# Third expert gate on GpSimd, and token Square, a gate and statistics steps placed elsewhere

## The edit

Per slot: ScalarE's Square of a strip's centred tokens moves from the head of the next slot to the end of this one, between the spreading of the values and the second exponential. The variance becomes one VectorE reduction over 65 columns (the 65th holds C times epsilon), and the factor of 1/C moves into the scale of a later copy. Gate 4's product goes from VectorE to GpSimd, with a copy by ScalarE. Gate 6's matmul goes ahead of the last transposes of the probabilities, and its copy ahead of theirs. VectorE adds the input before gate 7's product. On GpSimd the statistics steps of a batch item go behind `shift(j, 3)`. For the first item these steps, and its first normalisation, go to VectorE.

```diff
-ON_POOL = (2, 6)
+ON_POOL = (2, 4, 6)
-        xc2 = sb("xc2", [P, ROWS, C])
+        xc2 = sb("xc2", [P, ROWS, C + 1])
-        g_copy = sb("g_copy", [P, 2, BANK])
+        g_copy = sb("g_copy", [P, len(ON_POOL), BANK])
-        gate_done = sem("gate_done", MIXES)
+        gate_done = [sem(f"gate_done{n}", MIXES // 2) for n in range(2)]
...
 # TensorE, slot
                 if mixing:
                     experts(j - 3, 1)
+                if mixing:
+                    gates(j - 3, 6)
                 if attending:
                     turn_probs(j, 3, work)
                 if mixing:
                     gates(j - 3, 5)
-                    gates(j - 3, 6)
...
 # ScalarE
-                A(t_rout[:, :], B_E[:, :], ACT.Copy).then_inc(tt_ready.sem, 1)
+                A(t_rout[:, :], B_E[:, :], ACT.Copy, scale=float(C) ** 0.5).then_inc(tt_ready.sem, 1)
...
 # ScalarE, slot
-                if routing_on:
-                    square(j - 2)
...
                     copy_probs(j, 2)
+                if mixing:
+                    copy_gates(j - 3, 4)
                 if routing_on:
                     gate_exp(j - 2)
...
+                if mixing:
+                    copy_gates(j - 3, 6)
                 if attending:
                     copy_probs(j, 3)
-                if mixing:
-                    copy_gates(j - 3, 6)
...
                     spread_values(j + 1, 1 - p)
+                if outputting:
+                    square(j - 1)
+                if projecting:
                     exps(j + 1, 1)
...
 # VectorE
-                V.tensor_reduce(B_E[:, LN_AT + ROWS:LN_AT + 2 * ROWS], xc2[:, :, :], AX.X, ALU.add).then_inc(lvar.sem, 1)
-                dve.wait_ge(lvar.sem, lvar.at(g, 1))
-                V.tensor_scalar(ln[:, 2, :], B_E[:, LN_AT + ROWS:LN_AT + 2 * ROWS], 1.0 / C, LN_T_EPS, ALU.mult,
-                                ALU.add).then_inc(lvar.sem, 1)
+                V.tensor_reduce(ln[:, 2, :], xc2[:, :, :], AX.X, ALU.add).then_inc(lvar.sem, 1)
...
 # VectorE, first_statistics: variances, deviations, scaled_means, and
+                V.tensor_tensor(xn[:, :, :], xt[:, 0:4, :], rstd[:, 0:1, :].broadcast_to([P, 4, H]),
+                                ALU.mult).then_inc(xn_ready.sem, 1)
...
+                V.tensor_tensor(xn[:, :, :], xn[:, :, :], m_rstd[:, 0:1, :].broadcast_to([P, 4, H]),
+                                ALU.subtract).then_inc(xn_ready.sem, 1)
                 prepare_weights()
...
 # VectorE, slot
                     gate(j - 3, 1 - p, 3)
-                    gate(j - 3, 1 - p, 4)
...
                     maxima(j + 1, 0)
+                if outputting:
+                    add_input(j - 1, 1 - p)
                 if mixing:
                     gate(j - 3, 1 - p, 7)
                 if outputting:
-                    add_input(j - 1, 1 - p)
                     token_mean(j - 1, 1 - p)
...
 # GpSimd, slot
+                if attending:
+                    shift(j, 2)
+                    shift(j, 3)
+                if work.step == PLANES:
+                    variances(work.batch)
                 if work.step == SCALES:
                     deviations(work.batch)
                     scaled_means(work.batch)
-                if attending:
-                    shift(j, 2)
-                    shift(j, 3)
...
-                if work.step == PLANES:
-                    variances(work.batch)
                 if mixing:
+                    gate(j - 3, 1 - p, 4)
                     gate(j - 3, 1 - p, 6)
...
-            pipeline(pool, slot, add_planes, lambda batch: None, first_means)
+            pipeline(pool, slot, add_planes, lambda batch: None, lambda batch: None)
```

More of the change, by code:

```diff
@@ L212, in build @@
         xc2_ready = sem("xc2_ready")
-        lvar = sem("lvar", 2)
+        lvar = sem("lvar")
         lrstd = sem("lrstd")
@@ L515, in gates @@
                     pe.wait_ge(tg_dve.sem, tg_dve.at(g, ON_DVE.index(u - 2) + 1))
-                mm(B_GATE[u % 2][:, :], gate_sel16[:, u, :], g_t[:, :], start=True, stop=True).then_inc(gate_done.sem, 1)
+                mm(B_GATE[u % 2][:, :], gate_sel16[:, u, :], g_t[:, :], start=True, stop=True
+                   ).then_inc(gate_done[u % 2].sem, 1)
             def experts(g, pair):
@@ L682, in square @@
                 act.wait_ge(xc_ready.sem, xc_ready.at(g, 1))
-                A(xc2[:, :, :], xc[:, :, :], ACT.Square).then_inc(xc2_ready.sem, 1)
+                A(xc2[:, :, 0:C], xc[:, :, :], ACT.Square).then_inc(xc2_ready.sem, 1)
             def copy_tokens(g):
@@ L706, in copy_gates @@
             def copy_gates(g, u):
-                act.wait_ge(gate_done.sem, gate_done.at(g, u + 1))
-                A(g_copy[:, ON_POOL.index(u) % 2, :], B_G[:, :], ACT.Copy).then_inc(g_copied.sem, 1)
+                act.wait_ge(gate_done[u % 2].sem, gate_done[u % 2].at(g, u // 2 + 1))
+                A(g_copy[:, ON_POOL.index(u), :], B_G[:, :], ACT.Copy).then_inc(g_copied.sem, 1)
             def copy_result(g):
@@ L799, in prepare_weights @@
                                            in1=b_exp_all[:, :], op0=ALU.mult, op1=ALU.add).then_inc(set_dve.sem, 1)
+                V.memset(xc2[:, :, C:C + 1], C * LN_T_EPS).then_inc(set_dve.sem, 1)
                 dve.wait_ge(set_dve.sem, SET_DVE)
@@ L832, in first_statistics @@
                 total_planes(batch)
-                turn_root(batch)
+                dve.wait_ge(totals.sem, totals.at(batch, 2))
+                V.tensor_scalar(st[:, 2, :], st[:, 0, :], 1.0 / C, None, ALU.mult).then_inc(variance.sem, 1)
+                dve.wait_ge(variance.sem, variance.at(batch, 1))
+                V.tensor_tensor(st[:, 3, :], st[:, 2, :], st[:, 0, :], ALU.mult).then_inc(variance.sem, 1)
+                dve.wait_ge(variance.sem, variance.at(batch, 2))
+                V.tensor_tensor(st[:, 3, :], st[:, 1, :], st[:, 3, :], ALU.subtract).then_inc(variance.sem, 1)
@@ new lines, in first_statistics @@
+                dve.wait_ge(variance.sem, variance.at(batch, 3))
+                V.tensor_scalar(st[:, 4, :], st[:, 3, :], 0.0, 1.0 / C, ALU.max, ALU.mult).then_inc(variance.sem, 1)
+                dve.wait_ge(variance.sem, variance.at(batch, 4))
+                V.tensor_scalar(st[:, 4, :], st[:, 4, :], LN_C_EPS, None, ALU.add).then_inc(variance.sem, 1)
+                turn_root(batch)
+                r_std = rstd[:, batch % 2, :]
+                half, v = (st[:, n, :] for n in (3, 4))
+                dve.wait_ge(root_turned.sem, root_turned.at(batch, 1))
@@ new lines, in first_statistics @@
+                V.tensor_tensor(half, v, r_std, ALU.mult).then_inc(newton.sem, 1)
+                dve.wait_ge(newton.sem, newton.at(batch, 1))
+                V.tensor_tensor(half, half, r_std, ALU.mult).then_inc(newton.sem, 1)
+                dve.wait_ge(newton.sem, newton.at(batch, 2))
+                V.tensor_scalar(half, half, -0.5, 1.5, ALU.mult, ALU.add).then_inc(newton.sem, 1)
+                dve.wait_ge(newton.sem, newton.at(batch, 3))
+                V.tensor_tensor(r_std, r_std, half, ALU.mult).then_inc(rstd_ready.sem, 1)
@@ new lines, in first_statistics @@
+                dve.wait_ge(rstd_ready.sem, rstd_ready.at(batch, 1))
+                V.tensor_tensor(m_rstd[:, batch % 2, :], st[:, 2, :], r_std, ALU.mult).then_inc(mr_ready.sem, 1)
+                V.tensor_tensor(xn[:, :, :], xt[:, 0:4, :], rstd[:, 0:1, :].broadcast_to([P, 4, H]),
+                                ALU.mult).then_inc(xn_ready.sem, 1)
+                dve.wait_ge(mr_ready.sem, mr_ready.at(batch, 1))
+                dve.wait_ge(xn_ready.sem, xn_ready.at(0, 1))
+                V.tensor_tensor(xn[:, :, :], xn[:, :, :], m_rstd[:, 0:1, :].broadcast_to([P, 4, H]),
+                                ALU.subtract).then_inc(xn_ready.sem, 1)
@@ L948, in gate @@
             def gate(g, p, u):
-                dve.wait_ge(gate_done.sem, gate_done.at(g, u + 1))
+                dve.wait_ge(gate_done[u % 2].sem, gate_done[u % 2].at(g, u // 2 + 1))
                 if u == 0:
@@ L1069, in normalise_input @@
                 par = (g % (2 * STRIPS)) // STRIPS
+                pool.wait_ge(mr_ready.sem, mr_ready.at(g // STRIPS, 1))
                 pool.wait_ge(qkv_done.sem, qkv_done.at(g))
@@ L1091, in scale_tokens @@
             def scale_tokens(g):
-                pool.wait_ge(lvar.sem, lvar.at(g, 2))
+                pool.wait_ge(lvar.sem, lvar.at(g, 1))
                 G.tensor_tensor(ln[:, 3, :], ln[:, 2, :], mhalf[:, 0:ROWS], ALU.pow).then_inc(lrstd.sem, 1)
@@ L1102, in gate @@
                 pool.wait_ge(y_done.sem, y_done.at(g, max(u - TG + 1, 0)))
-                G.tensor_tensor(t_g[:, u % TG, :], t_t[:, p, u % 2, :], g_copy[:, n % 2, :],
+                G.tensor_tensor(t_g[:, u % TG, :], t_t[:, p, u % 2, :], g_copy[:, n, :],
                                 ALU.mult).then_inc(tg_pool.sem, 1)
@@ L1132, in slot @@
                     centre_tokens(j - 1, 1 - p)
[L1134 to L1138, removed]
```

(4 more changed lines are left out.)

## What the kernel has to compute

```python
# x is (4, 64, 128, 128) f32
x = x + attention(_ln_c(x), ...)          # 8x8 windows, 4 heads of 16, relative bias, projection
t = _to_tokens(x)                         # (4, 16384, 64)
n = _ln_t(t)                              # (t - mean) / sqrt(var + 1e-5) over the 64 channels
p = softmax(n @ router_w + router_b)
top_p, top_i = top_k(p, 2);  top_p = top_p / sum(top_p)
e = einsum('bnd,edc->bnec', n, expert_w) + expert_b     # 8 experts
t = t + sum_k top_p[k] * e[top_i[k]]
x = _from_tokens(t, x)
```

## Where the time went without the edit

| what | value |
|---|---|
| time, median of 3 (lowest to highest) | 1330.58 us (1327.98 to 1331.97) |
| the profiled execution: time, span | 1329.41 us, 1327.6 us |
| TensorE matmul busy | 1185.1 us (89%) |
| VectorE busy | 1102.0 us (83%) |
| GpSimd busy | 1012.0 us (76%) |
| ScalarE busy | 890.9 us (67%) |
| from 660 to 760 us: PE, DVE, ACT, POOL busy | 94.08, 85.53, 68.69, 76.03 us of 100 |

### One profiled run, no edit

One profiled execution on the slowest core, in us unless ns is written; L12 is line 12 of the kernel. 1 busy time (PEld: TensorE's weight loads), 2 busy tenths in 40 slices (PEclk: granted clock), 3 DMA queues, 4 the chain that ended last, 5 costly groups with the idle time before them and its releaser, 6 DMA issues.

```text
span 1327.6 us, 47504 instructions
## 1 busy us (share of the span) xinstructions
PE 1185.1 (89%) x19715; PEld 736.6 (55%) x19840; DVE 1102.0 (83%) x2362; ACT 890.9 (67%) x1679; POOL 1012.0 (76%) x873
## 2 busy tenths in 40 slices
PE   4579999998999999999899999999899999999975
PEld 3455655554565665555556556655555555556541
DVE  5458898898888889898888888989888888888874
ACT  5357777767666777767666777776667666766642
POOL 6467888878777888888777788887877777777652
PEclk8589999999999999999999999999999999999998
DMA  6012333322222233322222323331222222222221
GB/s 197 1 36 64 88 90 81 79 63 60 53 62 75 69 90 90 80 63 59 65 49 64 90 74 86 90 83 44 59 67 51 61 63 63 55 56 66 60 67 40
DMA packets 95621, 91.42 MB, mean 69 GB/s; under 512 B 26928, under 2 KB 62384, under 8 KB 95408
## 3 DMA queue, kind: packets, MB, share of 16 engines
q1 hardware_dynamic: 95408, 88.37, 26.3%
HBM read 35.90 MB, written 17.83 MB: 40 GB/s over the span
## 4 chain that ended last, share of the span: by engine, by line
PE 33%; ACT 25%; POOL 22%; DVE 13%; issue 7%; DMA 0%; POOLq 0%; SPq 0%; DVEq 0%; ACTq 0%
PE bank_y L527 9%; POOL t_g L1103 6%; PE bank_t L424 6%; ACT prob L671 6%; POOL prob L1081 5%; PE bank_s L409 5%; ACT v_bd L666 5%; POOL ln L1093 4%; DVE bank_e L877 3%; PE bank_g L516 3%; PE bank_s L383 3%; ACT y_out L713 3%; POOL t_n L1095 3%; ACT xc L683 3%; ACT g_copy L708 2%
## 5 line engine op out<-in xcount | busy, mean ns | idle before, releaser
L1103 POOL TENSOR_TENSOR t_g<-t_t,g_copy 128x512 f32<-128x512 f32 x128 | 165.1, 1290 | 184.7 <-ACT g_copy L708 184.4
L527 PE MATMUL bank_y<-t_g,w_exp 128*64 128x512 f32 x1024 | 263.9, 613 | 9.6 <-DVE t_g L953 4.5
L1081 POOL TENSOR_TENSOR prob<-prob,mx 128x512 f32<-128x512 f32 x256 | 261.5, 1042 | 13.8 <-DVE mx L845 13.2
L671 ACT ACTIVATE prob<-prob 128x512 f32<-128x512 f32 x256 | 162.9, 636 | 144.9 <-POOL prob L1081 143.3
L675 ACT ACTIVATE prob_t<-bank_t 128x512 f32<-128x512 f32 x256 | 153.7, 600 | 94.5 <-PE bank_t L424 94.4
L838 DVE TENSOR_TENSOR prob<-bank_s,rel 128x1024 f32<-128x1024 f32 x128 | 155.9, 1218 | 42.0 <-PE bank_s L409 42.0
L953 DVE TENSOR_TENSOR t_g<-t_t,bank_p 128x512 f32<-128x512 f32 x256 | 173.8, 679 | 8.4 <-PE bank_p L516 4.5
L424 PEld LDWEIGHTS bank_t<-idn,prob 128*128 128x128 f32 x1024 | 108.9, 142 | 123.7 <-issue 70.6
L424 PE MATMUL bank_t<-idn,prob 128*128 128x128 f32 x1024 | 168.6, 288 | 5.6 <-ACT prob_t L675 3.1
L845 DVE TENSOR_REDUCE mx<-prob 128x16 f32<-128x1024 f32 x128 | 154.8, 1209 | 0.1
L1093 POOL TENSOR_TENSOR ln<-ln,mhalf 128x8 f32<-128x8 f32 x64 | 105.5, 1649 | 64.3 <-DVE ln L879 64.3
(11 more groups left out here) (110 smaller groups left out, 2323.8 us busy)
## 6 DMA issues: line engine op xcount, KB each, us to landing
t_t<-t_rout SPq DMA_DIRECT2D x256, 128.0 KB, 2.4
x_in<-in_x SPq DMA_DIRECT2D x68, 256.0 KB, 3.3
r_b<-recip_rows SPq DMA_DIRECT2D x64, 256.0 KB
out_y<-y_out SPq DMA_DIRECT2D x128, 128.0 KB, 2.4
r_in<-sum_b SPq DMA_DIRECT2D x64, 16.0 KB
recip_rows<-r_out SPq DMA_DIRECT2D x64, 16.0 KB, 1.4
gate_sel<-in_sel SPq DMA_DIRECT2D x1, 512.0 KB, 3.6
rel<-in_relb SPq DMA_DIRECT2D x1, 256.0 KB, 2.8
```

What stands on the lines that cost most here:

```text
L527: mm(B_Y[C * a:C * a + C, :], w_exp[:, pair, :], t_g[:, (2 * pair + a) % TG, :], start=False, stop=(pair == MIXES // 2 - 1), skip_group_ch ...
L671: A(prob[:, i], prob[:, i], ACT.Exp).then_inc(p_ready.sem, 1)
L1081: G.tensor_tensor(sc, sc, mx[:, i, :].unsqueeze(2).broadcast_to([P, 2 * HEADS, NTOK]), ALU.subtract).then_inc(s_shifted.sem, 1)
L1103: G.tensor_tensor(t_g[:, u % TG, :], t_t[:, p, u % 2, :], g_copy[:, n % 2, :], ALU.mult).then_inc(tg_pool.sem, 1)
```

## Measured

Run time went down by 2.2%.

| kernel | median (lowest to highest) | ratio to before, 95% interval |
|---|---|---|
| before, same chip | 1330.82 us (1327.98 to 1331.97) | |
| changed | 1300.36 us (1300.01 to 1301.32) | 0.9775 (0.9758 to 0.9792) |

A forecast was written before the change was run, and what follows sets the result against it. No engine was taken as full; a loop of waits through GpSimd set the 18.9 us slot. Gains of 10 us in slots, 5 us from statistics and 4 us at the start made 19 us: 1312 us, range 1299 to 1327 us.

The forecast's parts named there:

- a loop of waits through GpSimd sets the slot: From one GpSimd shift to the next, waits across engines, with none full, were said to set a slot of 18.9 us.
- About 0.45 us won in the upper half of that loop: Square to scaled tokens: earlier Square and one small operation fewer were to shorten each slot by about 0.45 us.
- A net 0.35 us more in the lower half: GpSimd's gates to next shift: one more product of 1.29 us, less a vanished wait of 0.95 us, net 0.35 us longer.
- GpSimd's wait of 0.95 us before gate 6 goes: Lower half of the loop: gate 6's copy, now before the transposes of the probabilities, was to remove this 0.95 us wait.
- 0.17 us in about 62 slots, 10 us: Gain per slot, taken between 0.1 and up to 0.3 us, over all slots: 10 us of the forecast.
- 5 us for the statistics steps of the later batch items: Steps of about 2.7 us, three times in each of two slot kinds, now fall in GpSimd's waits: 5 us gained.
- 4 us at the start: First item's statistics and normalisation, moved to VectorE, which takes about half the time for like products: 4 us gained.
- The other side: GpSimd becomes what everything waits for, each slot grows about 0.3 us, near 1341 us; slower by over 0.3% had chance 0.10.

## Looking back

### Why the time fell by 30.5 us, and where the prediction was off

The main cause is Square's place in ScalarE's queue. Square used to stand behind the second exponential and the copy of the result, and VectorE (variance), GpSimd (power, scaling) and TensorE (transposes) waited for it in turn. Moved ahead of them, alone, it took 21.1 us off the kernel before (1331.43 to 1310.33 us); put back alone in the changed kernel it cost 13.4 us (1313.76 us). Next come the places of the batch statistics in GpSimd's queue: put back alone in the changed kernel they cost as much as Square, 13.7 us (1314.03 us), but they weren't moved alone in the kernel before. About 5 us came at the start, by the two traces, and the traces of the other runs bear it out roughly: the first power came at 77.2 to 80.0 us in the five with the first item's statistics on VectorE, at 84.0 to 85.0 us in the three without. The parts don't add up exactly, since each meets another limit next.

The prediction had 1312 us, in 1299 to 1327 us, and faster by over 0.3%. The time was 1300.36 us, in the range, but 1.4 us from its fast end, and the gain 30.5 us instead of 19. Step by step:

- **That a loop of waits through GpSimd sets the slot:** right for the kernel before. Work added to that loop (a third gate on GpSimd, nothing else) lengthened its slots from 18.87 to 19.12 us, a wait taken out of it shortened them to 18.45, though VectorE's load was lower in the first case and unchanged in the second.
- **About 0.45 us won in the upper half of that loop, by Square's place and the small operation taken out behind the variance:** right in size: 0.42 us by Square's place alone, in slots without loads; in those in which the next batch item is loaded, 0.29 us.
- **A net 0.35 us more in the lower half, by the third gate on GpSimd:** in the kernel before, the third gate alone cost 0.25 us in a slot without loads, and 10.3 us in all. For the changed kernel this term failed, as the gate costs nothing there: with the product back on VectorE the time was 1299.95 us. The loop through GpSimd isn't the limit there any more, so the extra 1.29 us fill its idle time, and the product taken off VectorE fills a gap too: VectorE waits 1.19 us for the scores with the third gate on GpSimd, and 0.37 us without.
- **That GpSimd's wait of 0.95 us before gate 6 goes because gate 6's copy comes before that of the transposes:** this step failed, since the early place isn't needed for it and has a price. In slots without loads GpSimd's product of gate 4 covers a late copy too, and the wait is gone either way. By the traces the early matmul delays TensorE's transposes and gate 5, and with it VectorE's queue, by 0.19 us. Without that move, all else as changed, the kernel took 1293.91 us, 6.4 us less.
- **0.17 us in about 62 slots, 10 us:** measured were 8.7 us in 27 slots without loads and 4.0 us in 27 with loads, 12.7 us in all (0.24 us a slot). That the figure came near was in part luck: the 0.35 us for the third gate never came due, and the 0.17 us that gate 6's early place cost, which I hadn't seen, took its place.
- **5 us for the statistics steps of the later batch items:** this term of the sum was mis-sized most: 13.7 us by experiment, 9.8 us by the lengths of the six slots in the traces of the kernel before and the changed one. The kernel before had no third gate in them, and that gate alone lengthened these six slots by 5.9 us. Each set of steps is some 2.7 us of GpSimd work, and with the steps at their old places the slots with the variances took 22.1 us instead of 18.8, more than the whole of it. Of six sets, 16 us of work, I had counted less than a third as lying on the path.
- **4 us at the start:** the first normalised input was ready 4.5 us earlier, the first power 5.0 us.
- **The other side**, GpSimd as the limit at 1341 us, didn't come about in the changed kernel. With the third gate alone the time was 1341.75 us, but the match is chance: the 1341 us were 0.3 us in each slot, less 9 us for the statistics, whereas there slots without loads grew by 0.25 us, those with loads not at all, and the six statistics slots by 5.9 us together.

Open: why a slot with loads lost 0.29 us by Square's place alone and nothing when Square was put back in the changed kernel, where gate 6's early matmul may have been the limit (it was worth 0.17 us there); Square back at its old place and gate 6 late together weren't tried. Why the variances at their old place cost more than their own length stays open too. Nor was the share of VectorE's small operation taken out behind the variance measured alone, or that of the added input ahead of gate 7; with gate 6 back the slots were 0.11 us shorter than with Square's place alone (18.34 against 18.45), which is all that these and the third gate brought together there; what each does alone stays open.

### What to carry to other kernels

Where several queues in order meet once a period and none is full, write the loop of waits down and look at what stands ahead of each of its pieces in its own queue: moving a 0.6 us piece of the least busy engine past two others whose results were needed only later was worth 21 us of 1331, while moving 0.7 us of work from a busier engine (VectorE) to GpSimd cost 10. Work that comes in few periods belongs where its engine waits anyway, and each move has to be timed again once the loop has changed: of the parts of this change, one was worth nothing in the end and one cost 6 us.

### What the runs showed of the hardware

GpSimd work slows VectorE's small operations where both read SBUF. At the start of the kernel before, VectorE prepared weights while GpSimd normalised the first input:

```profile
37.47 0.57 DVE L788 TENSOR_TENSOR b_exp<-b_exp,b_exp_part 128x128 f32<-128x128 f32 x1
...
38.70 1.26 POOL L1072 TENSOR_TENSOR xn<-xt,rstd 128x512 f32<-128x512 f32 x1 [0.27 <-POOL m_rstd L1037]
38.84 2.61 DVE L798 SCALAR_TENSOR_TENSOR b_exp_all<-b_exp_part,b_mask,b_exp_all 128x128 bf16<-128x128 bf16 x2
40.04 1.26 POOL L1075 TENSOR_TENSOR xn<-xn,m_rstd 128x512 f32<-128x512 f32 x1
```

In the changed kernel, with GpSimd at rest, the same operations took:

```profile
38.27 0.29 DVE L793 TENSOR_TENSOR b_exp<-b_exp,b_exp_part 128x128 f32<-128x128 f32 x1
...
39.15 0.74 DVE L803 SCALAR_TENSOR_TENSOR b_exp_all<-b_exp_part,b_mask,b_exp_all 128x128 bf16<-128x128 bf16 x2
```

0.57 us became 0.29 and 2.61 us 0.74, while GpSimd's two operations took 1.26 us each, as the same ones do later in the kernel (1.26 to 1.29). VectorE's two took 1.27 and 1.31 us: each began 0.10 to 0.14 us behind one of GpSimd's and ended 0.15 us behind it. The Trainium skill, "SBUF — State Buffer", section "Who interferes with whom", says that a VectorE instruction with two SBUF inputs contends with a GpSimd instruction that reads SBUF; this trace agrees, with 0.57 us against 0.29. The section calls the shared ports an exclusive lock; that VectorE's pair, started second, ended only with GpSimd's operations fits it. The gate products show no such thing: they read one operand from PSUM and take 0.68 us on VectorE under GpSimd's work.

TensorE's busy time is no measure of its work here: with the same 19,715 matmul records it was 1173.6 us in the changed kernel and 1185.4 us with gate 6's matmul put back, the faster of the two. And a power of 128x8 elements takes GpSimd 1.65 us, longer than a 128x512 product (1.29 us), within the loop that set the slot.
